# Layer 0 experts: another place for the SiLU and for the first weight splits in ScalarE's queue

### What does this kernel compute?

```python
logits = (xt @ gate_w.T + gate_b).astype(jnp.float32)
scores = jax.nn.softmax(logits, axis=-1)
top_w, top_i = jax.lax.top_k(scores, TOPK)
...
def expert(w1e, b1e, w3e, b3e, w2e, b2e):
    h = jax.nn.silu(xt @ w1e.T + b1e) * (xt @ w3e.T + b3e)
    return h @ w2e.T + b2e
outs = jax.vmap(expert)(w1, b1, w3, b3, w2, b2)
y = jnp.einsum('etd,te->td', outs, gate_dense)
z = jax.nn.silu(xt @ ws1.T + bs1) * (xt @ ws3.T + bs3) @ ws2.T + bs2
return (y + z).reshape(Bq, Sq, D)
```

### What was edited?

ScalarE's queue in this stage is put in another order. The splits of the first three chunks' weights go ahead of ScalarE's half of the turned tokens' copy. The SiLUs of chunks 0 and 1 go ahead of the copies of the first gates. In the loop the SiLU of chunk n+2 stands at the end of chunk n, behind the split of chunk n's hidden rows and the split of the down weights of chunk n+3; chunk n itself no longer begins with its SiLU. Before, the order for chunk n was SiLU of n, up split of n+3, hidden split of n, down split of n+3. The other engines' queues are as they were.

```diff
     def scalar(act):
-        turn.act(act)
-
         def up_weights_hi(i, r):
...
-        def chunk(i, r, end):
-            act.wait_ge(g_in[r // 2], 32 * i + 32)
+        def silu(i, r):
             act.wait_ge(up, 4 * i + (r + 1))
             act.activation(SL[:, r % 2, :], ps[2 + 2 * (r % 2)][:, :], ACT.Silu,
                            bias=BB[:, r // 2, r % 2:r % 2 + 1]).then_inc(sl, 1)
+
+        def chunk(i, r, end):
             if r == 0 or not end:
                 up_weights_hi(i + (r + 3) // 4, (r + 3) % 4)
             act.wait_ge(hf, 4 * i + (r + 3))
...
             act.copy(parts.H[0][r % 2], HF[:, r % 2, :]).then_inc(hh, 1)
             if r == 0 or not end:
                 down_weights_hi(i + (r + 3) // 4, (r + 3) % 4)
+            if r < 2 or not end:
+                act.wait_ge(g_in[(r + 2) % 4 // 2], 32 * (i + (r + 2) // 4) + 32)
+                silu(i + (r + 2) // 4, (r + 2) % 4)
 
         for r in range(3):
             up_weights_hi(0, r)
             down_weights_hi(0, r)
+        turn.act(act)
         router.act(act)
+        act.wait_ge(g_in[0], 16)
+        for r in range(2):
+            silu(0, r)
         router.act_gates(act, GB, g_in)
         with act.Fori(0, pairs - 1) as i:
             for r in range(4):
```

### What does the profiler show before the change?

One profiled execution on the slowest core, in us unless ns is written; L12 is line 12 of the kernel. 1 busy time (PEld: TensorE's weight loads), 2 busy tenths in 40 slices (PEclk: granted clock), 3 DMA queues, 4 the chain that ended last, 5 costly groups with the idle time before them and its releaser, 6 DMA issues. The chain is left out here.

```text
span 3059.2 us, 45649 instructions
## 1 busy us (share of the span) xinstructions
PE 2640.5 (86%) x15556; PEld 1654.3 (54%) x15556; DVE 1718.8 (56%) x3607; ACT 1495.6 (49%) x3363; POOL 964.6 (32%) x928
## 2 busy tenths in 40 slices
PE   5989889987989889978989899879899899859993
PEld 2557445454557444544566444545575444549993
DVE  4663466754754466746644467646644577545555
ACT  4735266634534366526443466427442566426651
POOL 1027321212036312221055222120164322147772
PEclk9999999999999999989999999989999999979997
DMA  3003000001003000010012000010021000057773
GB/s 86 2 22 120 32 1 1 1 8 29 22 25 127 1 1 1 1 36 1 22 66 87 0 1 1 1 36 1 22 87 65 1 1 1 1 138 226 222 220 120
DMA packets 87312, 140.30 MB, mean 46 GB/s; under 512 B 30539, under 2 KB 49685, under 8 KB 86049
## 3 DMA queue, kind: packets, MB, share of 16 engines
q1 hardware_dynamic: 81392, 125.34, 13.5%
q0 software_dynamic: 5696, 12.11, 1.3%
HBM read 124.95 MB, written 12.61 MB: 45 GB/s over the span
## 5 line engine op out<-in xcount | busy, mean ns | idle before, releaser
L1891 POOL TENSOR_TENSOR work<-work,KF 128x512 f32<-128x512 f32 x160 | 203.1, 1269 | 639.1 <-PE ps L1947 637.8
L1211 PE MATMUL ps<-parts 128*128 128x512 f32 x1440 | 351.4, 406 | 26.0 <-DVE work L1381 14.5
L1211 PEld LDWEIGHTS ps<-parts 128*128 128x128 f32 x1440 | 280.0, 196 | 99.6 <-issue 36.2
L1218 POOL TENSOR_TENSOR parts<-work,parts 128x256 fp32r<-128x256 f32 (+1 forms) x252 | 284.6, 1144 | 59.0 <-ACT parts L1661 42.2
L272 PE MATMUL ps<-ident_bf 128*128 128x512 bf16 x892 | 229.9, 404 | 71.7 <-POOL work L859 20.7
L2196 DVE TENSOR_TENSOR work<-ps,TB 128x512 f32<-128x512 f32 x320 | 205.9, 685 | 119.1 <-PE ps L1960 118.2
L2124 ACT ACTIVATE work<-work 128x512 f32<-128x512 f32 x320 | 195.4, 631 | 128.6 <-DVE work L2196 128.5
L272 PEld LDWEIGHTS ps<-ident_bf 128*128 128x128 bf16 x892 | 83.9, 103 | 208.1 <-POOL work L859 24.7
L1960 PE MATMUL ps<-work,W1S 64*128 64x512 f32 x640 | 180.7, 640 | 15.9 <-DVE work L2196 15.6
L1968 PE MATMUL ps<-work,W2B 128*64 128x512 f32 x640 | 172.7, 616 | 17.6 <-ACT work L2109 17.6
L1218 DVE TENSOR_TENSOR parts<-work,parts 128x512 fp32r<-128x512 f32 x172 | 142.9, 831 | 55.6 <-ACT parts L1327 55.0
(11 more groups left out here) (308 smaller groups left out, 5364.7 us busy)
## 6 DMA issues: line engine op xcount, KB each, us to landing
work<-in_w_e_dram SPq DMA_DIRECT2D x184, 256.0 KB, 3.3
work<-in_w_e_dram SPq DMA_DIRECT2D x40, 768.0 KB, 4.3
work<-in_w_qkv_dram SPq DMA_DIRECT2D x4, 3072.0 KB
work<-gates_dram SPq DMA_DIRECT2D x32, 256.0 KB, 3.4
tokens_dram<-X SPq DMA_DIRECT2D x8, 512.0 KB, 3.7
work<-results_dram SPq DMA_DIRECT2D x8, 512.0 KB, 5.7
work<-in_x_dram SPq DMA_DIRECT2D x5, 512.0 KB, 5.4
R<-in_ctx_dram SPq DMA_DIRECT2D x4, 512.0 KB, 4.1
```

Source lines behind the costliest of these rows:

```text
L1211: last = pe.matmul(out, self.W[a][slot][:, at(k):at(k) + P], rhs(b, k), start=start and n == 1, stop=stop and n == 3 * len(ks))
L1218: return eng.tensor_tensor(out, x, hi.bitcast(F32), ALU.subtract)
L1891: pool.tensor_tensor(SC[:, 8 * g:8 * g + 8], SC[:, 8 * g:8 * g + 8], core.KF[:, v // 4:v // 4 + 8], ALU.add).then_inc(kf, 1)
```

### How fast was the old version?

| | |
|---|---|
| time, median of 3 | 3066.86 us |
| the profiled execution's own time | 3061.02 us |
| its span | 3059.2 us |
| TensorE busy | 2640.5 us (86%) |
| VectorE busy | 1718.8 us (56%) |
| ScalarE busy | 1495.6 us (49%) |
| GpSimd busy | 964.6 us (32%) |
| expert matmuls, L1211 | 351.4 us busy, 26.0 us idle before them |
| granted clock over the span | 0.951 |

### What did the forecast say?

TensorE was taken to bound the steady loop. Per batch 1.5 + 0.2 - 0.5 is 1.2 us gained, drains add about 1 us; four batches give about 9 us, so 3058 us, range 3047 to 3067.

### What happened to the run time?

The kernel needs nearly the same time, 0.38% more.

The changed kernel takes 3078.08 us (median of seven runs, 3073.60 to 3084.66) beside 3066.86 us for the kernel before on the same chip: a ratio of 1.0038, with a 95% interval of 1.0028 to 1.0048. It is slower by 11.2 us where about 9 us less was forecast, and outside the range. The profiled execution took 3073.60 us, with a span of 3071.8 us against 3059.2 us.

The account below looks back on a forecast made before the run.

Parts of the forecast that it names:

- the old gaps: TensorE's idle 1.53 us before the first turn and 0.67 us at loop heads, three per batch, claimed to go.
- the price of the new chain: Steady loop, one up product's end to the start of the one after next: 5.8 us against 5.5 us of products.
- The count: In the loop, some 0.3 us lost at every second chunk, about six times per batch: 1.8 us.
- minus 0.2: Loop balance per batch: 1.8 us lost to the chain against 2.0 us regained at loop heads, a 0.2 us gain.
- the drains: Drain of TensorE's last products, counted busy beside each gap: 0.3 us at four gaps, about 1 us gained per batch.
- the early splits: At the start, splits wait for VectorE's semaphore near 214.5; the turned tokens' copy moves to about 216.5, losing 0.5 us.
- The named rival: Next expert's gate rows land after the waiting SiLU, half a microsecond each turn: about 3070 us; slower overall given 0.09.

### Why was the prediction wrong?

**The main cause.** GpSimd's queue was left in its old order while ScalarE's was turned round. ScalarE now takes an up split (the rounding of a chunk's up weights) only after the SiLU of the chunk two before it, GpSimd takes that split's rest (what the rounding left) and a rest of down weights before it reaches the gate product of the SiLU already done, and the gating (VectorE's bias and product) that frees TensorE's next bank waits for all of it. Two chunks take 9.0 us where TensorE needs 8.16 us, block after block in the loop, 0.84 us lost in each; about half of that is that GpSimd's two rests, now in the chain, and VectorE's rest of the hidden rows stretch each other. The runs show it: with the gate rows and bias rows loaded earlier alone the kernel took 3073.48 us and two chunks still 9.0 us; with the gate product moved ahead of both rests as well it took 3050.37 us, and two chunks took 8.16 us. With the down rest moved ahead of the up rest, one exchange in GpSimd's queue, it took 3058.87 us. The changed kernel takes 3078.08 us, the kernel before 3066.71 to 3068.72 us beside these runs.

**Right: the old gaps go.** The prediction had 1.53 us before the first turn and 0.67 us at three loop heads vanish. The first up product to the third went from 15.60 to 13.96 us (219.51 to 235.11 before, 218.21 to 232.17 after), and the table loads of the SiLU from 16 to 4. A loop head now waits for the new chain, as every other block does.

**The step that failed: the price of the new chain.** The prediction saw that GpSimd's old order puts two rests in front of the gate product, so the mechanism was right. It priced the chain from the end of one up product to the start of the one after next at 5.8 us against 5.5 us of products, "some 0.3 us at every second chunk, about six times per batch". In the changed kernel a block begins every 9.0 us and needs 8.16 us, so it loses 0.84 us. The term that was too small is GpSimd's two rests: taken at 1.97 us, as they stood in the trace of before, they take 2.44 us in the new order, which is most of the 0.54 us by which the loss of 0.84 exceeds the forecast 0.3. In both orders they run beside VectorE's rest of the hidden rows; before, VectorE's rest started during GpSimd's second one and was itself the longer for it, and now it starts during the first and GpSimd's second takes 1.19 us in place of 0.74. With VectorE's rest replaced by an operation on PSUM the two took 1.99 us and two chunks 8.5 to 8.65 us, close to the price of 0.3 us. What is left of the miss is TensorE's own rate, 5.44 us for 24 products (8.16 us for 36) and not 5.5, and less than 0.1 us in the chain's hand-overs. The count was off too: 32 such waits in four batches, eight per batch. Eight times 0.84 us are 6.7 us per batch, against the 2.9 us that three old loop heads cost with their drains (17.28 us a turn less 16.32, three times). That is plus 3.8 us where the prediction had minus 0.2, and with the drains minus 1.2. A chain that exceeds its budget by 0.3 us in 5.5 deserved a wider range on the slow side: half a microsecond more on any link turns the sign.

**Near in size, wrong in mechanism: the early splits.** The prediction took off half a microsecond per batch, because the splits would wait for a semaphore raised after the norm and delay ScalarE's copy. The semaphore came earlier, at 211.11 us, while VectorE still normalised; the splits were done in time. What was lost came from GpSimd's rests, which started beside VectorE's four normalised rows: 4.10 us in place of 1.38. ScalarE's copy then started 6.08 us behind the norm's root and not 4.24; 0.96 us of that came back, as VectorE's split of the tokens no longer met GpSimd (1.23 us in place of 2.19), and 0.88 us stayed. With the splits put back VectorE's four rows took 1.38 us again, and the kernel took 3070.49 us.

**The named rival was real, but second.** The prediction's way to the other side was that the next expert's rows would land after the SiLU that now waits for them, giving 3070 us. In the changed kernel 16 of 80 SiLUs wait for a load of bias rows. Loading them earlier, alone, was worth 0.5 us a batch in the stage. It counts for more once the main cause is gone: with the gate product moved alone the kernel took 3069.16 us, and the same with early rows 3050.37 us.

**The sum.** Per batch: minus 1.6 us at the start, plus 0.9 for the norm, plus 3.8 in the loop, plus 0.5 for late rows, makes 3.6; the stage, from the norm's root to the turn of the summed experts, grew by 3.8 us (108.57 to 112.36: plus 1.1 up to the first product, minus 1.6 from there to the third, plus 4.3 behind it). Four times that is 15 us, beside 12.6 us more span in the profiled execution and 11.2 us more in the medians; the 3 to 4 us between were not traced.

### What carries over to other kernels?

When one engine's in-order queue is turned round, walk every queue that consumes from it: an operation whose input is now ready early gains nothing if it stands behind one whose input is now late. Here the first move alone cost 11 us, and one exchange in the second queue made it a gain of 10 us (3058.87 beside 3068.72 us of before). When a chain is priced from the old trace, ask what the neighbouring engine does beside each of its durations in the new order, and which of the two starts first, above all for VectorE and GpSimd. And when a first remedy brings only half, look for the next wait in the same places before giving up the theory.

### What was not expected of the hardware?

VectorE and GpSimd cost each other more than the trace of before let one see, and which of the two paid went by which had started first. Two rests on GpSimd went from 1.97 to 2.44 us, one rest on VectorE from 1.00 to 1.37, a gate product on GpSimd from 1.29 to 1.74, and four normalised rows on VectorE, one SBUF tensor in each, from 1.38 to 4.10 us. An operation of VectorE's on PSUM in the same place took 0.69 us and left GpSimd's rests at 1.99 us.

In the kernel before, the loop paid for a table load of ScalarE's in each of its turns, 16 loads of 1.28 us; with two SiLUs put ahead of the loop there are 4, one per batch. The Trainium skill's page "ScalarE: Activation LUTs", section "What ACT_TABLE_LOAD costs", gives about 1283 ns for the load and about 1380 ns for a drain. The trace has the first and not the second: in the kernel before a load starts at 250.34 us, 0.01 us behind the end of a split, and the SiLU at 251.64 us.

A semaphore that VectorE raises with an instruction of its own, behind four operations in program order, came while these were still running: ScalarE's split was released at 211.11 us, and the four normalised rows ahead of the semaphore ran from 210.94 to 215.04 us.
